# A four-layer attention and expert kernel: expert stages in pairs of experts, and another split of the work at the head of fp8 attention

**Profiler page.** How to read it: one execution, slowest core, us unless ns; L and a number is a source line. 1 busy time by engine, 2 the same in 40 slices (tenths; PEclk the granted TensorE clock), 3 DMA queues, 4 the chain that set the end, 5 groups by cost and what they waited for, 6 DMA issues and landing times. The chain is left out here.

```text
span 1124.0 us, 20080 instructions
## 1 busy us (share of the span) xinstructions
PE 1028.4 (91%) x6449; PEld 804.0 (72%) x6449; DVE 779.1 (69%) x2061; ACT 566.9 (50%) x1338; POOL 333.3 (30%) x361
## 2 busy tenths in 40 slices
PE   7899999978998888899999999999987999899797
PEld 5799998857994635787878787787865455445576
DVE  4777777854335388878788887878787695665433
ACT  2556565532232103767676676767664422564232
POOL 3423232323740032425344252524210300010252
PEclk9999999999999999999999999999998999669999
DMA  6100000011200160001000010000000602400120
GB/s 191 38 29 20 30 20 1 1 40 39 64 15 5 48 207 29 29 29 29 29 28 29 27 56 29 28 28 19 0 1 9 113 1 72 106 13 1 53 62 19
DMA packets 43492, 44.54 MB, mean 40 GB/s; under 512 B 5906, under 2 KB 39442, under 8 KB 43026
## 3 DMA queue, kind: packets, MB, share of 16 engines
q1 hardware_dynamic: 43430, 43.72, 13.7%
HBM read 38.30 MB, written 3.83 MB: 37 GB/s over the span
## 5 line engine op out<-in xcount | busy, mean ns | idle before, releaser
L138 PE MATMUL ps<-sb_zeros 128*128 128x512 bf16 x463 | 110.2, 388 | 11.3 <-PEq L1008 3.3
L1672 POOL TENSOR_TENSOR sb_late_hrs<-sb_late_hve,sb_mhalf 128x4 f32<-128x4 f32 x56 | 57.0, 1017 | 187.0 <-DVE sb_late_hve L1552 187.0
L190 DVE TENSOR_SCALAR sb_prob<-sb_prob,sb_rinv 128x512 f32<-128x512 f32 (+1 forms) x192 | 107.0, 599 | 3.4
L1381 ACT ACTIVATE sb_late_qxn<-ps,sb_late_hnb,sb_late_hrs 128x128 f32<-128x128 f32 x224 | 84.3, 462 | 39.8 <-POOL sb_late_hnb L1673 39.8
L1413 ACT ACTIVATE sb_prob<-ps,sb_bias 128x512 f32<-128x512 f32 (+1 forms) x128 | 73.2, 579 | 54.0 <-DVE sb_bias L1559 54.0
L201 PE MATMUL ps<-sb_ident,sb_prob 128*128 128x128 f32 x640 | 86.2, 274 | 7.6 <-DVE sb_prob L190 7.1
L138 PEld LDWEIGHTS ps<-sb_zeros 128*128 128x128 bf16 x463 | 45.3, 100 | 64.5 <-issue 19.6
L201 PEld LDWEIGHTS ps<-sb_ident,sb_prob 128*128 128x128 f32 x640 | 74.1, 141 | 15.1 <-DVE sb_prob L190 8.9
L99 POOL TENSOR_TENSOR sb_rstd<-sb_veps,sb_mhalf 128x4 f32<-128x4 f32 x9 | 9.1, 1008 | 247.7 <-DVE sb_veps L90 247.7
L1233 PE MATMUL ps<-sb_late_kT,sb_late_qxT 128*128 128x512 f32 x128 | 62.7, 612 | 12.1 <-ACT sb_prob L1413 10.7
L459 ACT ACTIVATE sb_l_probTa<-ps 128x512 fp32r<-128x512 f32 x64 | 34.8, 595 | 63.3 <-PE ps L201 63.3
(11 more groups left out here) (377 smaller groups left out, 2950.6 us busy)
## 6 DMA issues: line engine op xcount, KB each, us to landing
sb_wo<-in_l_wproj SPq DMA_DIRECT2D x16, 256.0 KB, 2.7
sb_l0f_gu<-in_l_gu SPq DMA_DIRECT2D x10, 352.0 KB, 3.0
sb_l_kst<-l_k_scratch SPq DMA_DIRECT2D x8, 400.0 KB
sb_l3f_gu<-in_l_gu SPq DMA_DIRECT2D x9, 256.0 KB, 2.8
sb_wq<-in_l_wq SPq DMA_DIRECT2D x4, 512.0 KB, 3.9
sb_wo<-in_l_wo SPq DMA_DIRECT2D x4, 512.0 KB, 3.9
sb_wq<-in_l_wq SPq DMA_DIRECT2D x8, 256.0 KB, 3.2
sb_wq<-in_l_wqx SPq DMA_DIRECT2D x8, 256.0 KB, 3.2
```

Source lines behind the costliest of these rows:

```text
L138: e.matmul(m.ps[:, bank, :], m.zeros[:, 0:P], m.zeros[:, :], start=True, stop=True)
L190: last = e.tensor_scalar(m.prob[:, u % 2, t, 0:kc * P], m.prob[:, u % 2, t, 0:kc * P], m.rinv[:, u % 2, t:t + 1], None, ALU.mult)
L1381: last = e.activation(m.rows[:, j % 2, i * P:(i + 1) * P], m.ps[:, bank_of(f, first), i * P:(i + 1) * P], ACT.Identity, scale=m.hrs[:, j, ...
L1672: ch(e.tensor_tensor(m.hrs[:, j, :], m.hve[:, j, :], m.mhalf[:, 0:4], ALU.pow))
```

**Timings so far.**

- time, median of 3: 1120.92 us
- the profiled execution: time, span: 1125.74 us, 1124.0 us
- mean granted TensorE clock: 0.967
- busy TensorE, VectorE, ScalarE, GpSimd: 91%, 69%, 50%, 30%
- first expert stage (softmax routing): about 243 to 342 us of the span
- fp8 attention's head, from its start to the first scores: about 398 to 445 us
- last expert stage (sigmoid routing): about 1043 to 1124 us

**Reference program.**

```python
x = x + L0_ffn(layernorm(x))     # softmax routing, 8 experts with F = 176, and a shared one with F = 352
x = x + L1_xattn(layernorm(x))   # masked softmax attention against ctx
x = x + L2_xattn(layernorm(x))   # fp8 attention
x = x + L3_ffn(layernorm(x))     # sigmoid routing, 8 experts with F = 128, and a shared one with F = 128
# L0_ffn
gu = einsum('th,efh->tef', x, gate_up_weights)
act = silu(gu[..., :F]) * gu[..., F:]
y = einsum('tef,te,ehf->th', act, combine, down_weights) + shared(x)  # combine: scores of the top 2, else 0
# L3_ffn: for each of the top 2, xs = x * score; silu(xs @ w1) * (xs @ w3), then w2; plus shared(x)
# L2_xattn: ln_out is quantised four times, once for each of q, k, v and qx
xq = fp8_roundtrip(clip(ln_out / in_scale, -448, 448).astype(bfloat16))
q = ((xq * in_scale) @ wq.T) * w_scale
```

**Patch.** An expert unit holds two experts and one tile of tokens. In the first stage the pair's 352 rows of the way down are cut in pieces of 128, 128 and 96 instead of four of 88. In the last stage the shared expert stands alone and the other eight are in four pairs. The whole stage is one unrolled pipeline, the way down stands in front of the turning in each step, the split weights have two buffers, and the routing is computed between the first units. The first weights of fp8 attention are loaded and split in the stages before it; ScalarE scales the inputs ahead of their rounding and k's and v's behind it; the power of two lies in the weights of q and qx; v is quantised last; the first group of heads stands ahead of the loop.

```diff
+def plan_experts(m, gu_w, down_w, alone):
+
+
+    F = gu_w.shape[2] // 2
+    p = Named(F=F, alone=alone, before=list(m.moe_pairs), unit0=NT * m.moe_pairs[0])
+    p.pairs = (EXPERTS + 2) // 2
+    down_rows = down_w.rearrange("e f n -> (e f) n")
+
+    def experts(i):
+        if alone:
+            return range(2 * i - 1, 2 * i + 1) if i else range(1)
+        return range(2 * i, 2 * i + 2)
+
+    def chunks(i):
+        width = F * len(experts(i))
+        return [min(P, width - at) for at in range(0, width, P)]
+
+    def down_parts(i):
+        n = len(chunks(i))
+        return [(0, n - 1), (n - 1, n)] if n > 1 else [(0, 1)]
+
+    def count(x, i):
+        return p.before[x] + i + 1 - (x if alone else 0)
+
...
+    def load_down(e, i):
+        r = F * experts(i)[0]
+        for x, (a, b) in enumerate(down_parts(i)):
+            rows = chunks(i)[a]
+            e.dma_start(m.down[0:rows, a:b, :], down_rows[r + a * P:r + a * P + (b - a) * rows]
+                        .rearrange("(c p) n -> p c n", p=rows)).then_inc(m.moe_wd[x], 16)
 
...
+    def split_gate_up(e, ch, i):
+        for x in range(len(experts(i))):
+            e.wait_ge(m.moe_w[x], 16 * count(x, i))
+            split(e, ch, m.gu[:, x, :, :], [w[:, x, :, :] for w in m.gup[i % 2]], m.ones[:, 0:DC], m.moe_split[x])
+
+    def split_down(e, ch, i):
+        for x, (a, b) in enumerate(down_parts(i)):
+            rows = chunks(i)[a]
+            e.wait_ge(m.moe_wd[x], 16 * count(x, i))
+            split(e, ch, m.down[0:rows, a:b, :], [w[0:rows, a:b, :] for w in m.downp[i % 2]], m.ones[0:rows, a:b],
+                  m.moe_splitd[x])
...
 def stage_moe(nc, m, plan, n_norm, route_w, sigmoid, k_stage, n_route):
-    F, FC, chunks, shared, unit0, before = plan.F, plan.FC, plan.chunks, plan.shared, plan.unit0, plan.before
-    E = 4
-    U = E * NT
-    passes = EXPERTS // E
-    loop0 = unit0 + shared * NT
+
+
+    F, FF, pairs, unit0 = plan.F, 2 * plan.F, plan.pairs, plan.unit0
+    U = pairs * NT
+    GATE_BANK, TURN_BANK = (2, 4), (6, 7)
+    shared = len(plan.experts(0))
...
+            for i in range(1, pairs):
+                for x in range(len(plan.experts(i - 1))):
+                    e.wait_ge(m.moe_split[x], plan.count(x, i - 1))
+                plan.load_gate_up(e, i)
+                for x in range(len(plan.down_parts(i - 1))):
+                    e.wait_ge(m.moe_splitd[x], plan.count(x, i - 1))
+                plan.load_down(e, i)
...
+            for s in range(U + 2):
+                if s < U:
+                    i, t = divmod(s, NT)
+                    if s >= 2:
+                        e.wait_ge(m.moe_h, unit0 + s - 1)
+                    for x in range(len(plan.experts(i))):
                         if t == 0:
-                            e.wait_ge(m.moe_split[slot], loads[s // NT])
-                        if u >= 2:
-                            e.wait_ge(m.moe_h, n - 1)
+                            e.wait_ge(m.moe_split[x], plan.count(x, i))
                         for c in range(DC):
-                            last = matmul_split(e, m.ps[:, 2 + u % 2, 0:2 * F],
-                                                [x[:, c, t * P:(t + 1) * P] for x in (m.xna, m.xnb)],
-                                                [w[:, slot, c, 0:2 * F] for w in (m.gua, m.gub)], c == 0, c == DC - 1)
-                        last.then_inc(m.moe_gu, 1)
-                    if 1 <= s <= n_units:
-                        u, n = s - 1, n0 + s - 1
-                        e.wait_ge(m.moe_h, n + 1)
-                        if u >= 2:
-                            e.wait_ge(m.moe_hT_low, n - 1)
-                        for c in range(chunks):
-                            last = e.transpose(m.ps[0:FC, 4 + u % 2, c * P:(c + 1) * P],
-                                               m.h[:, u % 2, c * FC:(c + 1) * FC], m.ident[:, :])
-                        last.then_inc(m.moe_hT, 1)
-                    if s >= 2:
-                        u, n, slot, t = s - 2, n0 + s - 2, slots[(s - 2) // NT], (s - 2) % NT
-                        e.wait_ge(m.moe_hT_low, n + 1)
-                        if t == 0:
-                            e.wait_ge(m.moe_splitd[slot], loads[u // NT])
-                        for c in range(chunks):
-                            last = matmul_split(e, y_tile(m, t),
-                                                [h[0:FC, u % 2, c * P:(c + 1) * P] for h in (m.hTa, m.hTb)],
-                                                [w[0:FC, slot, c, :] for w in (m.downa, m.downb)], False, False)
-                        last.then_inc(m.moe_down, 1)
-
-            units(unit0, plan.slots, [before[s] for s in plan.slots])
-            with e.Fori(0, passes) as i:
-                units(loop0 + U * i, [k % 2 for k in range(E)],
-                      [before[k % 2] + E // 2 * i + (k // 2 + 1) for k in range(E)])
+                            last = matmul_split(e, m.ps[:, GATE_BANK[s % 2] + x, 0:FF],
+                                                [v[:, c, t * P:(t + 1) * P] for v in (m.xna, m.xnb)],
+                                                [w[:, x, c, :] for w in m.gup[i % 2]], c == 0, c == DC - 1)
+                    last.then_inc(m.moe_gu, 1)
+                if s >= 2:
+                    u = s - 2
+                    i, t = divmod(u, NT)
+                    e.wait_ge(m.moe_hT_low, unit0 + u + 1)
+                    if t == 0:
+                        for x in range(len(plan.down_parts(i))):
+                            e.wait_ge(m.moe_splitd[x], plan.count(x, i))
+                    for c, r in enumerate(plan.chunks(i)):
+                        last = matmul_split(e, y_tile(m, t), [v[0:r, u % 2, c * P:(c + 1) * P] for v in (m.hTa, m.hTb)],
+                                            [w[0:r, c, :] for w in m.downp[i % 2]], False, False)
+                    last.then_inc(m.moe_down, 1)
+                if 1 <= s <= U:
+                    u = s - 1
+                    e.wait_ge(m.moe_h, unit0 + u + 1)
+                    for c, r in enumerate(plan.chunks(u // NT)):
+                        last = e.transpose(m.ps[0:r, TURN_BANK[u % 2], c * P:(c + 1) * P],
+                                           m.h[:, u % 2, c * P:c * P + r], m.ident[:, :])
+                    last.then_inc(m.moe_hT, 1)
             pe_close_y(e, m)
...
-                    if u == n_units:
-                        break
-                    e.wait_ge(m.moe_gu, n + 1)
+            e.activation(m.scratch[:, :], m.ones[:, 0:1], ACT.Silu)
+
+            for s in range(U + 1):
+                if s < U:
+                    i, t = divmod(s, NT)
+                    bank = GATE_BANK[s % 2]
+                    e.wait_ge(m.moe_gu, unit0 + s + 1)
+                    if s >= 2:
+                        e.wait_ge(m.moe_h, unit0 + s - 1)
+                    if sigmoid:
+                        if s == NT:
+                            e.wait_ge(m.moe_comb, k_stage + 1)
+                        for x, expert in enumerate(plan.experts(i)):
+                            last = e.activation(m.silu[:, s % 2, x * F:(x + 1) * F], m.ps[:, bank + x, 0:F], ACT.Silu,
+                                                scale=m.comb[:, t, expert:expert + 1])
+                    else:
+                        last = e.activation(m.silu[:, s % 2, :].rearrange("p (x n) -> p x n", x=2),
+                                            m.ps[:, bank:bank + 2, 0:F], ACT.Silu)
+                    last.then_inc(m.moe_silu, 1)
+                if s >= 1:
+                    u = s - 1
+                    w = len(plan.chunks(u // NT)) * P
...
-                    if sigmoid:
-                        if u == 0 and isinstance(first, int):
-                            e.wait_ge(m.moe_comb, k_stage + 1)
-                        e.activation(m.silu[:, u % 2, 0:F], m.ps[:, 2 + u % 2, 0:F], ACT.Silu,
-                                     scale=m.comb[:, u % NT, bass.ds(first + u // NT, 1)]).then_inc(m.moe_silu, 1)
-                    else:
-                        e.activation(m.silu[:, u % 2, 0:F], m.ps[:, 2 + u % 2, 0:F], ACT.Silu)\
-                            .then_inc(m.moe_silu, 1)
-
-            units(unit0, shared * NT, 0)
-            with e.Fori(0, passes) as i:
-                units(loop0 + U * i, U, i * E + shared)
+                        e.wait_ge(m.moe_down, unit0 + u - 1)
+                    e.activation(m.hTa[:, u % 2, 0:w], m.ps[:, TURN_BANK[u % 2], 0:w], ACT.Copy).then_inc(m.moe_hT_out, 1)
 
...
-                units(loop0 + U * i, U, i * E + shared)
+
+            def gate(s):
+                i, t = divmod(s, NT)
+                e.wait_ge(m.moe_silu, unit0 + s + 1)
+                if s >= 2:
+                    e.wait_ge(m.moe_hT, unit0 + s - 1)
+                for x, expert in enumerate(plan.experts(i)):
+                    last = e.scalar_tensor_tensor(
+                        out=m.h[:, s % 2, x * F:(x + 1) * F], in0=m.ps[:, GATE_BANK[s % 2] + x, F:FF],
```

(229 more changed lines are left out.)

231 lines of the change are left out of this document (64 added, 167 removed).

**Forecast.** TensorE was taken to bound the first expert stage, VectorE's chain the head of fp8 attention. Gains 15 + 7 + 10 - 2 = 30 us took 1120.92 to 1091 us, range 1077 to 1106 us in 8 of 10 cases.

**Effect.** Faster: a run takes 3.6% less time than it did.

The changed kernel takes 1078.22 us (median of 4 runs, 1074.35 to 1085.69); the kernel before, run again beside it, 1118.63 us (median of 4). The ratio is 0.9641, with a 95% interval of 0.9576 to 0.9705: 40 us faster.

What follows compares the result with a forecast made beforehand.

Steps and rivals of the forecast that it cites:

- First expert stage, forecast 15 us: First expert stage, TensorE-bound: fewer matmuls and turnings, routing wait, low clock and empty pipeline places filled, about 15 us less.
- 60 matmuls of 0.12 us and 20 turnings: First expert stage: 60 of 240 way-down matmuls go, 7.2 us; with 20 fewer turnings and fewer hand-overs 9 us.
- the two places where a pipeline ran empty: First expert stage: both places are filled with work, estimated at 1.5 us each with restart.
- Last expert stage, forecast 7 us: Last expert stage: matmuls stay, waiting goes; with the restarts 7 us less.
- what can go is waiting, 7.6 us: Last expert stage: TensorE's removable time is waits of 7.6 us, 3.9 of it for routing.
- Head of fp8 attention, forecast 10 us: Head of fp8 attention: VectorE's chain sets the end; earlier splitting, moved scalings and later v rounding give 10 us net.
- 12 us there and 2 us coming back: Head of fp8 attention: scores start near 433 instead of 444.93; part returns in the first group, 10 us net.
- 3 us and 1 us to the earlier split: Head of fp8 attention: splitting earlier saves 3 us in the second norm's last step, 1 us in first scaling and rounding.
- v's work: fp8 attention: v's rounding, 3.9 us, moves behind the first scores and partly returns as work in the first group.
- Masked attention, forecast 2 us slower: Masked attention: the splitting moved earlier slows VectorE there, costing 2 us.
- earlier splitting slows VectorE: Masked attention: the reason given for its 2 us loss, splitting done earlier slowing VectorE.
- The rival forecast: Unrolled steps: pairs double hand-overs, TensorE waits about 1.5 us in each of 40 steps, near 1145 us; slower: chance 0.03.

**Why the prediction was right in sum, and where its parts were wrong.**

The forecast was 1091 us, 1077 to 1106 us, and the time is 1078.22 us: faster as forecast, near the lower end. The main cause is the expert stages, 26.1 of the 47.8 us by which the two profiled executions differ (97.3 to 80.8 us and 75.0 to 65.4 us), and in them the pairs: with two experts in a unit, but the orders of TensorE and ScalarE as before, the stages took 79.2 and 64.3 us (1074.5 us for the kernel, on a chip where the kernel before took 1124.5 us), while the new orders with one expert per unit made the kernel 1.6% slower (1134.1 us against 1115.6 us). In the first stage the pairs leave TensorE fewer matmuls, as three pieces of rows do the work of four, 9.4 us; in the last they hide a round of engines that had set the pace, 10.7 us. The unrolled stage, which takes away the two places where a pipeline ran empty, was not run without the pairs; its share is read from the distances of the turnings only.

The forecast gave the expert stages and the head of fp8 attention 32 us and took 2 us off for masked attention; the three parts measured 36.9 us in the two profiled executions. Taken from the median of 1118.63 us that leaves 1081.7 us. The last 3.5 us down to 1078.22 lie outside the parts that the forecast counted, and it has no term for them: that the sum came out inside the range owes something to luck.

**First expert stage, forecast 15 us, measured 16.5 us: right, for the reason given.** The forecast took 60 matmuls of 0.12 us and 20 turnings away and called it 9 us. The step went from 3.79 us (two units of 1.89) to 3.32 us, 20 times 0.47 = 9.4 us. With pieces of 88 rows put back in the pairs the step was 3.79 us again, the old pace to 0.01 us. So here nothing but TensorE's own work set the pace. The other 7 us are, by the distances of the turnings, the first turning 1.0 us earlier (a wait of 2.71 us for routing before, none after), 1.2 us of low clock behind it, and the two places where a pipeline ran empty, 1.9 and 2.0 us where the forecast had estimated 1.5 us each; about 1 us stays without a place.

**Last expert stage, forecast 7 us, measured 9.6 us: near, but by luck; the step that failed is "what can go is waiting, 7.6 us".** The matmuls per expert stayed, as forecast. The list of waits showed 7.6 us, and the list for the changed kernel still has 6.7 us for what VectorE hands over, one of 3.7 us for the routing among them. What went was the pace, 1.52 us per expert before, 2.37 us per pair after: 16 x (2 x 1.52 - 2.37) = 10.7 us. The unit before was held by a round of turning, copy, silu, gated product and the next turning, 0.37 + 0.24 + 0.51 + 0.40 us by the starts. The list of TensorE's waits did not show it, since between two turnings its matmuls and short gaps filled the 1.52 us. A pair doubles the matmuls of a step, but not the round: from the turning's start to the product's end it took 1.47 us with one expert and 1.96 us with a pair (in the kernel with ScalarE's copy in front of the silu, where they stand one behind the other). TensorE's own work, 2.37 us, then sets the pace.

What else changed in this stage largely cancels. The two places where a pipeline ran empty are gone, 1.8 and 2.0 us by the distances of the turnings, which the forecast had in its 7 us. The routing is not hidden: three steps around it took 5.83, 3.09 and 2.70 us instead of 2.37, 4.5 us in all, where before a wait of 3.89 us stood ahead of one turning. And the first gate matmul starts 2.5 us later (12.24 us from the stage's start, 9.75 before), while the norm's last step, beside GpSimd's splitting, went from 2.15 to 3.87 us; the first turning is all the same 0.5 us earlier than before.

**The orders, which the forecast didn't price and the change names: no gain.** In the pairs, the way down in front of the turning gives the same step as the turning first (3.31 and 2.37 us), and where the pipeline runs empty it costs TensorE two waits of 1.17 us in the first stage. With the turning put in front again, and nothing else changed, the kernel took 1071.0 us, on a chip where the kernel before took 1124.5 us. But orders can be wrong: with ScalarE's copy in front of the silu and the way down in front of the turning the steps rose to 3.82 and 3.17 us and the kernel to 1109.8 us. The estimate for that kernel was no change: it counted the round of turning, copy, silu and product, and left out that VectorE's low part stands behind the product and the way down in front of the turning, which makes one round of all six.

**Head of fp8 attention, forecast 10 us, measured 10.8 us: right.** From the start of its stage to the first scores 46.5 us became 35.7; the forecast had 12 us there and 2 us coming back. The forecast gave 3 us and 1 us to the earlier split; with GpSimd's split put back into this stage the first scores came 4.3 us later and the stage took 3.6 us more, and the norm's last step 4.63 us instead of 1.38 us. The remaining 7 us belong to the scalings on ScalarE and v's later place; these two weren't taken apart. Nothing came back in the first group of heads, where the forecast had put v's work: the whole stage is shorter by the same 10.8 us.

**Masked attention, forecast 2 us slower, measured 1.7 us faster: wrong.** The step that failed is "earlier splitting slows VectorE". With the split in this stage VectorE was busy for 15.07 us, without it for 15.02 us, and the stage took 32.0 us in both. The 1.7 us go with the granted clock: 33.7 us at 0.95 before and 32.0 us at 1.00 after, while two other kernels whose stage has the changed kernel's code took 34.3 us at 0.93 and 34.7 us at 0.92.

**What the forecast left out: the granted clock.** The last attention, the same code, took 108.3 us at a mean clock of 0.80 before and 101.8 us at 0.90 after. Over all nine traces its length goes with the clock, from 98.7 us at 0.95 to 111.7 us at 0.76, so, as an estimate from these two, a hundredth of the clock is worth 0.7 us. That is 6.5 of the 47.8 us between the two profiled executions; with masked attention's 1.7 us and the 1.5 us of the feed-forward behind fp8 attention (69.7 us at 0.93 before, 68.2 us at 0.95 after) it is 9.7 us. Whether the change moves the clock there is open: the three traces of kernels with one expert per unit had 0.76 to 0.84, the six with pairs 0.81 to 0.95. Over more runs it averages out in part: the medians differ by 40.4 us. Of TensorE's clock the Trainium skill, in TensorE: Matmul & The Clock Gate, part 1, says that it is granted either in full or at half rate; by that, as an estimate, a mean of 0.80 is a stretch with 40% of its time at 1.2 GHz. The trace agrees: in the middle of that stage of the kernel before, the granted clock was 0.50 for 25 us on end, with TensorE busy nearly all the time:

```profile
975.00:1000.00 25.00, 24.64 (x152) 12.59 (x152) 15.64 (x23) 14.62 (x30) 3.60 (x4) 0.50 0.12 33
```

**The rival forecast, pairs that double each hand-over and cost 1.5 us in each of 40 steps, did not come.** The steady steps of both stages have no wait of TensorE in the list, and in the last stage's the matmuls start 0.12 us apart.

**What to carry to other kernels.**

Where several engines hand a tile round, write the round down from the starts in the timeline, with every job that an engine's fixed order puts between, and compare it with the work of the busiest engine in the same step; a list of that engine's waits doesn't show it. Doubling the work per step can lengthen the round by less than the work (here from 1.47 to 1.96 us) and so free the busiest engine. Once it does, changing the order brings nothing to the steady step, and an order of TensorE and one of ScalarE that each work can together make a longer round. Fill the full height of 128 rows in each matmul's contraction where rows can be joined across weights: here matmuls of 88, 96 and 128 rows all started 0.12 us apart, so time went by the number of pieces, not by their height.

**What the runs showed of the hardware.**

Small operations of VectorE next to large ones of GpSimd. In the last expert stage of the changed kernel the four first operations of the routing's marks, on 128x8 elements, meet GpSimd's splitting (VectorE, then GpSimd):

```profile
1022.75 3.35 DVE L694 TENSOR_SCALAR sb_hot<-sb_iota,sb_topf 128x8 f32<-128x8 f32 x4
1026.14 1.71 DVE L697 SCALAR_TENSOR_TENSOR sb_hot<-sb_iota,sb_topf,sb_hot 128x8 f32<-128x8 f32 x4
```

```profile
1022.66 1.04 POOL L741 TENSOR_TENSOR sb_l3e_gua<-sb_l3e_gu,sb_ones 128x512 fp32r<-128x512 f32 x1 [6.43 <-PE ps L155]
1023.78 1.30 POOL L742 TENSOR_TENSOR sb_l3e_gub<-sb_l3e_gu,sb_l3e_gua 128x512 fp32r<-128x512 f32 x1
1025.04 1.04 POOL L741 TENSOR_TENSOR sb_l3e_gua<-sb_l3e_gu,sb_ones 128x512 fp32r<-128x512 f32 x1
```

They took 3.35 us, and the next four, of the next line, 1.71 us; before, without GpSimd beside them, 0.63 and 0.64 us. TensorE's wait of 3.66 us ends at 1028.71. The Trainium skill, SBUF — State Buffer, section "Who interferes with whom", says that VectorE in a mode that uses two ports, which a tensor_scalar can enter, and GpSimd share a pair of ports, and that whichever issues first has it for the whole instruction while the other waits. The trace agrees as far as it goes: 3.35 us for the four is about what three of GpSimd's operations beside them take (1.04 + 1.30 + 1.04 us). That the mode was used is not shown. Yet in masked attention the same kind of splitting cost VectorE's operations next to nothing, 15.07 us busy against 15.02 us; there it was one of GpSimd's that took longer, 1.56 us instead of 1.04, begun 0.02 us behind a tensor_scalar of VectorE. How much such a meeting costs differs from one to the next: with pieces of 88 rows the routing's second four operations met it and took 3.27 us, begun 0.06 us ahead of GpSimd's; in the first stage of the changed kernel, begun 0.30 us ahead, they took 1.75 us.
